# State-space mixer and FFN on one core: input projections of four units computed in the second unit and kept in DRAM, the loop written out, other slot tables

## What was changed

The input projections of units 3, 4, 5 and 6 are computed during the pass of unit 1, one after the other, in the PSUM bank of the down product, with the context in rows of `gu` that the FFN does not use yet. ScalarE copies the results to other rows of `gu`, and a DMA stores each (512 KB) to DRAM. In the pass before its own, such a unit loads its projection into `xin`; ScalarE starts the convolution from there. The other units project as before. The hardware loop is written out. The slot tables are others.

```diff
+AHEAD = (3, 4, 5, 6)
+AHEAD_ROWS = (0, 4, 0, 4)
-TILE_SLOTS = ((8, 9, 9, 10, 11, 12, 12, 13, 14, 14, 15, 16, 17, 18, 19, 19),
-              (6, 7, 7, 8, 8, 9, 9, 10, 10, 11, 11, 12, 12, 13, 13, 15),
-              (8, 9, 10, 11, 12, 13, 14, 15, 16, 17, 18, 19, 20, 21, 22, 22),
+TILE_SLOTS = ((8, 8, 9, 10, 10, 12, 12, 13, 14, 14, 15, 16, 16, 18, 19, 19),
+              (5, 6, 7, 7, 8, 8, 9, 10, 10, 11, 11, 12, 13, 13, 15, 15),
+              (6, 6, 7, 9, 10, 11, 12, 15, 15, 16, 16, 17, 20, 20, 22, 23),
...
-NTURN_SLOTS = ((5, 6), (5, 5), (5, 6), (5, 6), (5, 6))
-XPROJ_SLOT = 9
-DT_SLOT = (10, 11)
+NTURN_SLOTS = ((4, 4), (3, 4), (4, 4), (4, 4), (4, 4), (4, 4))
+XPROJ_SLOT = 8
+DT_SLOT = (9, 10)
...
-TAKE_NORM_SLOTS = ((7, 7), (5, 5), (7, 7), (7, 7), (7, 7))
+TAKE_NORM_SLOTS = ((6, 6), (5, 5), (6, 6), (6, 6), (6, 6), (6, 6))
...
-SOFT_SLOT = (11, 12)
-SOFT_EXP_SLOT = 13
-SOFT_LN_SLOT = 14
-STEP_SLOT = 14
+SOFT_SLOT = (10, 11)
+SOFT_EXP_SLOT = 12
+SOFT_LN_SLOT = 13
+STEP_SLOT = 13
...
-CONV_SLOT = ((4, 4, 4), (7, 7, 7))
-STATS_Z_SLOT = 2
+CONV_SLOT = ((4, 4, 4), (6, 7, 7))
+STATS_Z_SLOT = 0
...
-FINISH_SLOTS = ((4, 8), (4, 8), (0, 4), (10, 15), (4, 8))
-GATE_SLOT = 1
+FINISH_SLOTS = ((4, 9), (4, 9), (0, 3), (15, 15), (4, 9), (4, 9))
+GATE_SLOT = 0
+AHEAD_SLOT = ((0, 1), (3, 5), (6, 6), (7, 7))
+KEEP_AHEAD_SLOT = ((1, 1), (4, 5), (6, 7), (7, 8))
...
-            unit(0, 0, False)
-            unit(0, 1, False)
-            unit(1, 0, False)
-            with eng.Fori(0, BATCH - 2) as i:
-                unit(i + 1, 1, True)
-                unit(i + 2, 0, True)
-            unit(BATCH - 1, 1, False)
-            unit(BATCH, 0, False)
-            unit(BATCH, 1, False)
+            for u in range(UNITS + 2):
+                unit(u // HALVES, u % HALVES)
...
+            def load_ahead(k):
+
+                sp.wait_ge(low_stored[4 + k // 2], 16)
+                sp.dma_start(ahead_ctx(k), ctx_t[AHEAD[k]]
+                             ).then_inc(ahead_loaded[k], 16)
+
+            def store_ahead(k):
+
+                sp.wait_ge(ahead_taken, 2 * (k + 1))
+                sp.dma_start(ahead_x[k], gu[:, AHEAD_ROWS[k]:AHEAD_ROWS[k] + ET, :].rearrange("p e t -> p (e t)")
+                             ).then_inc(ahead_stored[k], 16)
+
+            def load_xin(u):
+
+                sp.wait_ge(head_ready, u + 1)
+                sp.wait_ge(ahead_stored[AHEAD.index(u)], 16)
+                sp.dma_start(xin[:, :, TAPS - 1:], ahead_x[AHEAD.index(u)].rearrange("p (e t) -> p e t", e=ET)
+                             ).then_inc(xin_loaded, 16)
...
-                    if prepares and jp == 0 and (inside or u > 0):
-                        load_ctx(u + 1)
+                    if prepares and jp == 0 and u > 0:
+                        if u + 1 in AHEAD:
+                            load_xin(u + 1)
+                        else:
+                            load_ctx(u + 1)
...
+            def project_ahead(k, i):
+
+                pe.wait_ge(ahead_loaded[k], 16)
+
+                wait(pe, ahead_taken, 2 * k + i)
+                data = ahead_ctx(k)
+                for e in range(2):
+                    et = 2 * i + e
+                    for c in range(CT):
+                        mm = nc.tensor.matmul(ps[DOWN_BANK][:, e * L:(e + 1) * L], win[:, c, et * P:(et + 1) * P],
+                                              data[:, c, :], start=(c == 0), stop=(c == CT - 1))
+                mm.then_inc(ahead_done, 1)
...
+                    for k in range(len(AHEAD)):
+                        for i in range(2):
+                            if u == 1 and n == AHEAD_SLOT[k][i]:
+                                project_ahead(k, i)
...
-                        if prepares and n == IN_SLOT[i]:
+                        if prepares and n == IN_SLOT[i] and u + 1 not in AHEAD:
                             project_in(u + 1, i, turns)
...
+            def start_conv(u, i):
+
                 bank = ps[in_bank(u, i)]
...
+                    src = xin[:, et, TAPS - 1:] if u in AHEAD else bank[:, e * L:(e + 1) * L]
+                    a = nc.scalar.activation(bank[:, e * L:(e + 1) * L], src, ACT.Identity,
                                              scale=cw[:, et, TAPS - 1:TAPS], bias=cb[:, et:et + 1])
                 a.then_inc(conv_started, 1)
...
+            def take_ahead(u, i):
+
+                act.wait_ge(xin_loaded, 16 * (AHEAD.index(u) + 1))
+                if i == 0:
+
+                    act.wait_ge(x2_ready, 2 * (u - 1))
+                else:
+                    act.wait_ge(conv_step, 2 * (TAPS - 1) * u + TAPS - 1)
+                start_conv(u, i)
+
+            def keep_ahead(k, i):
+
+                act.wait_ge(ahead_done, 2 * k + i + 1)
+
+                act.wait_ge(low_stored[2 + k] if k < 2 else ahead_stored[k - 2], 16)
+                nc.scalar.activation(gu[:, AHEAD_ROWS[k] + 2 * i:AHEAD_ROWS[k] + 2 * i + 2, :],
+                                     ps[DOWN_BANK][:].rearrange("p (e t) -> p e t", e=2), ACT.Copy
+                                     ).then_inc(ahead_taken, 1)
...
+                    if n == 0 and u + 1 in AHEAD:
+                        keep_head(u + 1, 1 - h)
...
                         if prepares and n == TAKE_IN_SLOT[i]:
-                            take_in(u + 1, 1 - h, i)
+                            if u + 1 in AHEAD:
+                                take_ahead(u + 1, i)
+                            else:
+                                take_in(u + 1, 1 - h, i)
```

More of the change, by code:

```diff
@@ L86, in wait @@
 def wait(eng, sem, count):
-    if not isinstance(count, int) or count > 0:
+    if count > 0:
         eng.wait_ge(sem, count)
@@ L184, in build @@
         zeros_made = sem("zeros_made")
+        ahead_loaded = [sem(f"ahead_loaded{k}") for k in range(len(AHEAD))]
+        ahead_done = sem("ahead_done")
+        ahead_taken = sem("ahead_taken")
+        ahead_stored = [sem(f"ahead_stored{k}") for k in range(len(AHEAD))]
+        xin_loaded = sem("xin_loaded")
         proj_done = sem("proj_done")
@@ L238, in build, with schedule, stages, phase @@
         block = stack.enter_context(nc.Block())
-        def schedule(eng, unit):
-            unit(0, 0, False)
-            unit(0, 1, False)
-            unit(1, 0, False)
-            with eng.Fori(0, BATCH - 2) as i:
-                unit(i + 1, 1, True)
-                unit(i + 2, 0, True)
-            unit(BATCH - 1, 1, False)
-            unit(BATCH, 0, False)
-            unit(BATCH, 1, False)
-        def stages(u, inside):
-            scans, prepares = inside or u < UNITS, inside or u < UNITS - 1
-            turns, downs = inside or 0 <= u - 1 < UNITS, inside or 0 <= u - 2 < UNITS
+        def schedule(unit):
+            for u in range(UNITS + 2):
+                unit(u // HALVES, u % HALVES)
+        def stages(u):
+            scans, prepares = u < UNITS, u < UNITS - 1
+            turns, downs = 0 <= u - 1 < UNITS, 0 <= u - 2 < UNITS
             return scans, prepares, turns, downs
-        def phase(u, inside):
-            return 0 if inside or 1 < u < UNITS - 1 else 4 if u <= 1 else u - UNITS + 2
-        def due(slots, u, n, inside, lag=0):
+        def phase(u):
+            return u - UNITS + 2 if u >= UNITS - 1 else 4 if u <= 1 else 5 if u == 2 else 0
+        def due(slots, u, n, lag=0):
             found = []
             for back in (1, 2):
-                if inside or 0 <= u - back < UNITS:
-                    own = slots[3] if not inside and u - back == 0 else slots[2] if not inside and u - back == UNITS - 1 else slots[1] if not inside and (
+                if 0 <= u - back < UNITS:
+                    own = slots[3] if u - back == 0 else slots[2] if u - back == UNITS - 1 else slots[1] if (
                         u - back == UNITS - 2) else slots[0]
@@ L270, in due, with ahead_ctx, projected @@
             return found
+        def ahead_ctx(k):
+            return gu[:, 2 * ET + CT * k:2 * ET + CT * (k + 1), :]
+        def projected(u):
+            return len([q for q in range(u) if q not in AHEAD])
         def in_bank(u, i):
-            return 2 if isinstance(u, int) and u == 0 and i == 1 else TURN_BANK
+            return 2 if u == 0 and i == 1 else TURN_BANK
         def dt_bank(u, i):
-            return 0 if isinstance(u, int) and u == 0 and i == 1 else TURN_BANK
+            return 0 if u == 0 and i == 1 else TURN_BANK
         @block.sync
@@ L293, in load_x2 @@
             def load_x2(u, h):
-                if isinstance(u, int) and u < 2:
+                if u < 2:
                     sp.wait_ge(low_stored[h], 16)
@@ L354, in _, with unit @@
                 load_raw(tile)
-            def unit(b, h, inside):
+            def unit(b, h):
                 u = HALVES * b + h
-                scans, prepares, _, downs = stages(u, inside)
+                scans, prepares, _, downs = stages(u)
                 for jp in range(PAIRS):
-                    if prepares and jp == 0 and (inside or u > 0):
```

(125 more changed lines are left out.)

52 lines of the change are left out of this document (25 added, 27 removed), and 12 rows, old and new, of tables (DOWN_SLOTS, TILE_SLOTS).

## What the kernel has to compute

```python
# ctx: (4, 512, 256), x: (4, 512, 512); all float32
def mixer(hidden, z):                      # hidden = ctx, z = layernorm(x)
    x = einsum('ed,bld->bel', in_proj_w, hidden)          # the input projection
    xc = causal depthwise convolution of x, 4 taps
    u = silu(xc + conv_b)
    x_dbl = einsum('ke,bel->bkl', x_proj_w, u)            # dt_lo (16), B (16), C (16)
    delta = softplus(einsum('er,brl->bel', dt_proj_w, dt_lo) + dt_proj_b)
    for t: state = state * exp(delta_t * A) + (delta_t * u_t) * B_t;  y_t = sum_n state * C_t
    return swapaxes((y + D * u) * silu(z), 1, 2)
x = x + mixer(ctx, layernorm(x))
h = layernorm(x)
return x + (silu(h @ w_gate.T) * (h @ w_up.T)) @ w_down.T  # hidden width 2048
```

## The kernel as it stood

| | |
|---|---|
| median of 3 runs | 868.26 us (867.07 to 870.11) |
| the profiled execution | 866.83 us, span 865.0 us |
| TensorE busy | 738.6 us (85%) |
| VectorE busy | 677.7 us (78%) |
| GpSimd busy | 624.7 us (72%) |
| ScalarE busy | 450.1 us (52%) |
| mean DMA rate | 189 GB/s |
| chain that ended last | TensorE 39%, VectorE 26%, issue 14%, GpSimd 11%, ScalarE 8% |

### Its profile

How to read it: one execution, slowest core, us unless ns; L and a number is a source line. 1 busy time by engine, 2 the same in 40 slices (tenths; PEclk the granted TensorE clock), 3 DMA queues, 4 the chain that set the end, 5 groups by cost and what they waited for, 6 DMA issues and landing times.

```text
span 865.0 us, 12659 instructions
## 1 busy us (share of the span) xinstructions
PE 738.6 (85%) x4036; PEld 551.2 (64%) x4036; DVE 677.7 (78%) x1015; ACT 450.1 (52%) x959; POOL 624.7 (72%) x445
## 2 busy tenths in 40 slices
PE   3377632998999989997997989997999799998997
PEld 2132212887578756885686847875688578847883
DVE  4799899989997999789976899799979967632220
ACT  5768746663666455654765366645665434201010
POOL 3689968889898978798889678797989866550000
PEclk8597865999999999999999899999999999998999
DMA  8466568896569655885578446775687667622420
GB/s 311 160 216 224 206 203 252 252 266 208 139 185 249 204 163 158 242 284 159 125 233 241 150 133 179 233 256 152 169 234 231 171 159 223 210 54 99 146 73 24
DMA packets 58789, 163.85 MB, mean 189 GB/s; under 512 B 6864, under 2 KB 7248, under 8 KB 58720
## 3 DMA queue, kind: packets, MB, share of 16 engines
q1 hardware_dynamic: 33808, 72.28, 25.6%
q10 hardware_dynamic: 17856, 65.02, 21.5%
q0 software_dynamic: 7056, 25.69, 15.9%
HBM read 124.43 MB, written 12.85 MB: 159 GB/s over the span
## 4 chain that ended last, share of the span: by engine, by line
PE 39%; DVE 26%; issue 14%; POOL 11%; ACT 8%; DVEq 1%; ACTq 0%; SPq 0%; POOLq 0%; DMA 0%
PE ps L514 24%; PE ps L494 10%; DVE st L1055 7%; DVE st L1036 5%; POOL st L851 5%; DVE st L1050 4%; ACT ps_da L689 2%; POOL st L858 2%; PE ps L446 2%; DVE ps L962 2%; PE ps L418 2%; POOL acc L869 1%; PE ps L432 1%; POOL gate L889 1%; DVE gu L1101 1%
## 5 line engine op out<-in xcount | busy, mean ns | idle before, releaser
L851 POOL TENSOR_TENSOR st<-st,crow 128x1024 f32<-128x1024 f32 x128 | 312.4, 2449 | 70.2 <-DVE st L1055 65.2
L514 PE MATMUL ps<-xhigh,whigh 128*128 128x256 f32 x1024 | 323.7, 316 | 34.8 <-DVE gu L1101 18.5
L689 ACT ACTIVATE ps_da<-delta,decay 128x255 f32<-128x255 f32 (+1 forms) x512 | 220.6, 468 | 164.1 <-DVE st L1055 90.4
L514 PE MATMUL ps<-xlow,whigh 128*128 128x256 f32 x1024 | 292.7, 286 | 2.8 <-issue 2.8
L514 PE MATMUL ps<-xhigh,wlow 128*128 128x256 f32 x1024 | 292.7, 286 | 0.0
L494 PE MATMUL ps<-wd,gu 128*128 128x512 f32 x512 | 239.3, 599 | 13.5 <-DVE x L1107 11.8
L514 PEld LDWEIGHTS ps<-xhigh,whigh 128*128 128x128 f32 x1024 | 199.0, 194 | 59.0 <-issue 31.0
L514 PEld LDWEIGHTS ps<-xlow,whigh 128*128 128x128 f32 x1024 | 199.2, 195 | 16.7 <-issue 16.7
L514 PEld LDWEIGHTS ps<-xhigh,wlow 128*128 128x128 f32 x1024 | 198.7, 194 | 2.8 <-issue 2.8
L1055 DVE TENSOR_TENSOR_SCAN st<-ps_da,carry,st 128x256 f32<-128x256 f32 x256 | 175.3, 733 | 2.2 <-DVE st L1036 1.7
L1036 DVE TENSOR_TENSOR st<-ps_du,brow 128x1024 f32<-128x1024 f32 x128 | 154.5, 1207 | 4.7 <-issue 3.1
(11 more groups left out here) (92 smaller groups left out, 577.7 us busy)
## 6 DMA issues: line engine op xcount, KB each, us to landing
wlow<-low_parts ACTq DMA_DIRECT2D x124, 512.0 KB, 4.2
acc<-st POOLq DMA_DIRECT2D x49, 512.0 KB, 6.6
brow<-bc_rows SPq DMA_DIRECT2D x64, 256.0 KB, 5.4
crow<-bc_rows SPq DMA_DIRECT2D x64, 256.0 KB, 4.0
xch<-in_x SPq DMA_DIRECT2D x4, 1024.0 KB, 7.9
wd<-in_w_gu SPq DMA_DIRECT2D x8, 512.0 KB, 8.8
low_parts<-wd SPq DMA_DIRECT2D x8, 512.0 KB, 5.0
x<-in_x SPq DMA_DIRECT2D x8, 512.0 KB, 5.4
```

Of the source, the lines that this page charges most:

```text
L514: mm = nc.tensor.matmul(bank[:, i * L:(i + 1) * L], weights, data[:, k, :], start=(k == 0 and m == 0), stop=(k == DT - 1 and m == 2))
L689: a = nc.scalar.activation(ps_da[i][:, e, 1 - h:], delta[h][:, et, 1 - h:], ACT.Exp, scale=decay[:, et, n:n + 1])
L851: nc.gpsimd.tensor_tensor(s[:], s[:], crow[n // 2 % 2][:, n % 2:n % 2 + 1, :].broadcast_to([P, ET, L]), ALU.mult).then_inc(scaled, 1)
```

## A guess before measuring

The prediction took a mixed chain across engines, none alone the limit, to bound the steady loop. Of an upper sum of 19 us it counted 11 us for projections and 5 for the loop, 16 us: 852 us, range 839 to 864.

## Timing with the edit

Run time went down by 3.5%.

| | before | after | ratio |
|---|---|---|---|
| median | 869.18 us | 839.33 us | 0.9651 (95% interval 0.9611 to 0.969) |
| span of the profiled execution | 865.0 us | 834.7 us | |

The kernel got 3.5% faster, about 30 us, nearly twice the 16 us that were forecast. The median of before is now that of four runs; with three it was 868.26 us.

What follows compares the result with a forecast made beforehand.

Steps and rivals of the forecast that it cites:

- 11 of its 16 us: Steady loop: four units' projections leave TensorE, 14 us, counted as 11 because VectorE and GpSimd have little slack.
- a possible cost of 8 us: Loop's units, in the slower outcome: they stay at VectorE's pace and the other order of slots costs some 8 us.
- the two pauses of TensorE on the chain: Loop's return: 2.59 and 2.75 us of issue on the chain, 5.3 us together, removed by writing the loop out.
- The eight half projections: Second unit: added at 3.49 us each at the lower clock; nearly all fits into 32 us of idle time.
- the worst case: Second unit's first feed held back about 10 us, slot order costing 8 us, loop's 5 gained: 881 us; slower, chance 0.10.
- 28 us of TensorE: Second unit: TensorE time added by eight half projections at 3.49 us each, at the lower clock.

## Looking back

### Why the direction was right and the gain twice what was forecast

**The main cause.** The new tables of slots carry more than half of the gain: with the loop written out and every projection left in its place they took the kernel from 857.75 to 841.35 us, 16.4 us, without removing any work. Writing the loop out had taken it from about 869 to 857.75 us. Adding the projections ahead on top brought 841.35 to 839.33 us, 2 us, which the spread of the runs does not resolve. As far as the projections go, that the time fell was luck: the forecast counted 11 of its 16 us on them, and with the loop written out and the projections ahead, but the old tables, the kernel took 862.15 us, only about 7 us less than before.

In what follows a pass is the stretch from one unit's last gating on GpSimd to that of the next unit, in which one unit is scanned.

**The step that failed first: the tables were counted as nothing.** The forecast summed removed work (projections, the loop's return) and named the new order of the slots only as a possible cost of 8 us. Measured, the order is worth 16 us: by the profiled spans 20.7 us (857.0 to 836.3; the first was the longest of its four executions, the second the shortest), of which 10.3 lie in the passes of units 2 to 6, 6.6 in the two stretches behind them, and 3.8 ahead of them. In a pass the gain goes with waiting that went: VectorE's waits for ScalarE's tanh of a gate tile in the pass of unit 4 fell from 8.1 to 3.4 us, GpSimd's for VectorE's scans from 5.1 to 0.6. It takes both halves of the tables. The preparation one slot earlier with the old tiles took 864.69 us. The new tiles with the old preparation took 857.57 us: the last two stretches gained 6.6 us, but the passes of units 2 to 6 took 454.2 us, as with neither half (453.7), against 443.4 with both. A reading that fits this, though no run isolates it: engines that work in order pass a delay on, and a tile moved forward on TensorE only helps if what VectorE and ScalarE are to do before it has moved too.

**The step that failed next: 3.5 us less on TensorE is not 2.75 us less in a pass.** The forecast took 11 us for four projections out of the loop, since a half projection of 1.74 us stood on the chain of waits. With the old tables and the projections computed ahead the kernel took 862.15 us, 4 us more than with the loop written out alone; with the new tables they are worth about 2 us. TensorE alone does not set the pace of a pass. When a third of the gate and up products was left out under the old tables, TensorE was busy 9.9 us less in the pass of unit 6, and the pass fell by 1.8 us, from 91.19 to 89.41; the mean of five passes is 2.3 us (453.7 to 442.2 us in all) for 11.1 us less busy. About a fifth of what TensorE loses comes back, so 3.5 us are worth some 0.7 us by this estimate, not 2.75. At the end, where no scan runs, the same cut came back in full, 15.6 us of 15.7. VectorE and GpSimd, each busy 81 of 91 us, were close behind TensorE: with the products left out TensorE's waits for VectorE rose from 3.5 to 7.5 us in the pass of unit 6. TensorE's clock took a part too, granted at 0.92 there instead of 0.98.

The Trainium skill, page Perfetto Trace Analysis, section Identifying Performance Opportunities, warns that the busy share of the matmuls is no good measure of how close TensorE is to its limit, and tells to judge its headroom by the share of the peak rate that the matmuls reach and by the busy share of the weight loads. For the weight loads the trace agrees: in the pass of unit 6 the matmuls were busy 85.10 us of 91.19, but the weight loads 66.22, below VectorE's 81.50 and GpSimd's 81.03, and little came back of TensorE's cut. What counts is the rank among the engines and not the share: in the last stretch, where the cut came back in full, the weight loads were busy 65.27 us of 96.19, but VectorE only 19.76.

**The loop was right in kind and mis-sized.** The forecast took 5 us from the two pauses of TensorE on the chain, 2.59 and 2.75 us. Writing the loop out alone is worth 8.0 us by the profiled spans and 11 us by the medians; the pass with the return fell from 98.3 to 90.0 us. Two things were not counted: VectorE and ScalarE stood still as well, 3.11 and 6.09 us, and behind its pauses TensorE was granted half its clock, 1.2 GHz, for a stretch in which it issued 16 matmuls in 4 us where it later issued 32. Clocks of 0.50 and 0.69 over two stretches of 4 us are 3.2 us of full clock; with the pauses that makes 8.6 us, by this estimate, near the 8.3 us of the pass, but no run takes the one without the other. The Trainium skill, page Runtime: NRT & Kernel Launch, section Instruction fetch mechanics, says that a taken branch to code that the engine does not hold makes it wait until that code is fetched. The trace agrees in that several engines show idle time with no releaser at the loop's return, with eight packets on the queues that carry instructions between 468 and 475 us, and that both are gone in the kernel without the branch (one packet between 462 and 486 us); which fetch took how long no run here shows.

**The second unit was judged rightly in the main.** The eight half projections were to fit into 32 us of idle time on TensorE, and the worst case was a first feed held back by 10 us. With the old tables the first feed starts at 151.99 us with them and at 151.53 without; with the new tables at 148.86 and 144.24 us. So they held it back by 0.5 and 4.6 us, and the pass of the second unit ended 2.3 and 1.2 us later (205.2 against 202.9 us, 200.3 against 199.1). They did not cost 28 us of TensorE, because TensorE, kept busier, had the higher clock for most of them: 1.9 to 2.4 us a half, one at 3.58. What they brought later under the new tables, 2.8 us by the profiled spans, is partly paid there, and 1.6 of the 2.8 lie in the pass of unit 6, which lost no projection.

**What stays open.** Whether the projections ahead are worth anything under the new tables: 2.0 us by the medians and 1.6 by the profiled spans lie within the spread of either kernel's runs. How much of the tables' 16 us is TensorE's clock, which rose from 0.934 to 0.953 of full over the execution while the same 4036 matmuls were busy 8.0 us less. What the slots of the norm and of the gating, which were moved in both halves, do by themselves. And whether less work on TensorE would bring more under the new tables: it was taken out under the old ones only, in a single execution.

### What to carry to other kernels

Where three engines that work in order are each busy near 90% of a pass, as here, the order in which they are served can be worth more than removed work: look for waits that pass from engine to engine (TensorE's tile, ScalarE's tanh, VectorE's product) and move all the links of such a chain together, since one half of the new tables gained nothing here and the other cost 7 us. Before counting work that leaves an engine, ask what its neighbours' busy times allow: here about a fifth of TensorE's time came back in the passes and all of it at the end. And count a hardware loop's return on all engines, with what TensorE's clock loses behind it.

### What the runs showed of the hardware that was not expected

The pass with the return of a loop whose body holds two units was 8.3 us longer than with the loop written out. At the return there were idle times of 2.59 and 2.75 us on TensorE, 3.11 us on VectorE and 6.09 us on ScalarE for which the profile names no releaser, then a granted clock of 0.50 and 0.69 in two stretches of 4 us; without the loop it was 1.00 there.

The other way round in the second unit: with half projections of 1.9 to 2.4 us ahead of it, the first feed's matmuls stood 0.12 us apart from the start, where after an idle time of 10.88 us they had stood 0.21 us apart for the first 5 us.

With less to do TensorE also had a lower clock: with 368 matmuls in the pass of unit 6 instead of 498 the granted clock was 0.92 instead of 0.98.
